# Slicing weights kept dense, transposed by head pairs and placed block-diagonally by DMA; first graph stages in halves; new stage order

## The diff under test

The softmax weights stay dense in `sw` (128 x 8 heads x 64). GpSimd alone divides, all 128 rows. The slice sums use matmuls of 64 rows instead of 128. Two heads are transposed at a time: 4 transposes in one bank instead of 8 in two. ScalarE copies the 128x512 result to `swp`, and four DMAs of SyncE per tile place it into `swT`, which GpSimd has zeroed (8 memsets of 128x1024). The output bias no longer enters by a matmul of three bf16 parts; it is loaded on all rows and GpSimd adds it to X once per group (Xb), and the small ScalarE and VectorE steps that split it (P3) are gone. In the first group the A stages run on halves of two tiles in two PSUM banks, and x arrives in two loads. All five lists of the stage order are new.

```diff
@@ last part @@
 PE Fb
-                                         m.swbd[t % 2][:, h, b, :], m.fx[t % 2][:, h, :], start=True, stop=True)
+                        last = pe.matmul(b_st[h // 4][rows, (h % 4) * HPW:(h % 4 + 1) * HPW], m.sw[t % 2][rows, h, :],
+                                         m.fx[t % 2][rows, h, :], start=True, stop=True)
 PE Ft
-                for h in range(HEADS):
-                    last = pe.transpose(b_st[h // 4][:, (h % 4) * P:(h % 4 + 1) * P],
-                                        m.swbd[t % 2][:, h, :, :].rearrange("p b g -> p (b g)"), m.ident[:])
+                for k in range(KT):
+                    last = pe.transpose(b_st[0][:, k * P:(k + 1) * P],
+                                        m.sw[t % 2][:, 2 * k:2 * k + 2, :].rearrange("p h g -> p (h g)"), m.ident[:])
 PE Se
-                pe.wait_ge(s.swT, T + 1)
+                pe.wait_ge(q.swT_in, 64 * T + 64)
 PE Sg
-                pe.matmul(b_fin[:, 0:D], m.ones3[:], m.bias3[:], start=True, stop=False)
 ACT Ft
-                act.copy(m.swT[g % 2][t][:].rearrange("p (b h) c -> p b (h c)", b=2), m.banks[:, 2:4, :]).then_inc(s.swT, 1)
+                after(act, q.swT_in, 64 * (T - 1))
+                act.copy(m.swp[t % 2][:].rearrange("p k c -> p (k c)"), b_st[0][:]).then_inc(s.swp, 1)
 POOL
+            def Wz(g, t):
+                pool.memset(m.swT[g][t][:], 0.0).then_inc(s.zeroed, 1)
 POOL Fe
-                pool.tensor_tensor(m.swbd[t % 2][0:NODES, :, 0, :], by_head(m.em[t % 2][:])[0:NODES],
-                                   spread(m.rden[:])[0:NODES], ALU.mult).then_inc(s.swbd0, 1)
+                pool.tensor_tensor(m.sw[t % 2][:], by_head(m.em[t % 2][:]), spread(m.rden[t % 2][:]),
+                                   ALU.mult).then_inc(s.sw, 1)
+            def Xb(g):
+                pool.wait_ge(v.normed2, g + 1)
+                bias = m.out_b[:].rearrange("p (t o) -> p t o", t=1).to_broadcast([P, TPG, D])
+                pool.tensor_tensor(X[:, tiles_of(g), :], X[:, tiles_of(g), :], bias, ALU.add).then_inc(s.biased, 1)
 DVE Fe
-                dve.tensor_tensor(m.swbd[t % 2][NODES:, :, 1, :], by_head(m.em[t % 2][:])[NODES:],
-                                  spread(m.rden[:])[NODES:], ALU.mult).then_inc(s.swbd, 1)
 SP
+            def Ft(g, t):
+                T = TPG * g + t
+                sp.wait_ge(s.swp, T + 1)
+                sp.wait_ge(s.zeroed, T + 1)
+                after(sp, q.swT_in, 64 * T)
+                for side in range(2):
+                    for b in range(2):
+                        rows, heads = slice(side * SLICES, (side + 1) * SLICES), m.swT[g][t][:].rearrange("p (k s) c -> p k s c", s=2)
+                        sp.dma_start(heads[half_rows(b), :, side, half_rows(b)],
+                                     m.swp[t % 2][rows, :, half_rows(b)]).then_inc(q.swT_in, 16)
@@ first part, group 0, one stage of fifteen @@
-            def A3(g):
-                after(pe, s.normed, g + 1)
+            def A3(g, h=None):
+                pe.wait_ge(s.normed, upto(g, h))
...
-                for t in range(TPG):
-                    last = pe.transpose(bA[:, tok(t)], A.xh[:, t, :], m.ident[:])
-                last.then_inc(s.hT_ps, 1)
+                for t in span(h):
+                    last = pe.transpose(a_bank(h)[:, tok(t)], A.xh[:, t, :], m.ident[:])
+                last.then_inc(s.hT_ps, halves(h))
@@ new helpers @@
+def span(h):
+    return range(TPG) if h is None else range(HALF * h, HALF * h + HALF)
+        return psY[1] if h == 1 else bA          # a_bank(h)
@@ FIRST_ORDER, start of the tensor list @@
-    "tensor": """Hot-12 Hot-1 Hot-1 K1 A3 A4 Hot-7 A6 A7 A8 Hot-5 Warm-0 P0-0 Warm-1 Warm-2 A14 A15 Hot-2 H-0 ...
+    "tensor": """Hot-12 Hot-1 Hot-1 Hot-7 K1 A3-0 A3-1 A4-0 A4-1 A6-0 A6-1 A7-0 A7-1 A8-0 A8-1 Hot-5 Warm-0 P0-0 A14-0
+        A14-1 Warm-1 A15 Warm-2 Hot-2 H-0 ...
@@ LAST_ORDER, gpsimd @@
-    "gpsimd": """C1' Fe-0 Fe-1 Fe-2 Fe-3 C10' Fe-0' Fe-1' Pd-0 Fe-2' Fe-3' Sb-0 Pd-1 Sb-1 ...
+    "gpsimd": """C1' Fe-0 Fe-1 Wz-0 Fe-2 Wz-1 Fe-3 C10' Fe-0' Fe-1' Wz-2 Wz-3 Fe-2' Wz-0' Wz-1' Fe-3' Pd-0 Sb-0 Xb Xb'
+        Pd-1 Pd-2 Pd-3 Sb-1 ...
```

More of the change, by code:

```diff
@@ L100 @@
+    "sync": """K0 K1 W-0 K2 P0-0 P5-1 P5-0 P6-0 K3 W-2 W-1 W-3 P5-2 P1-0 W-4 P1-1 P5-3 P6-1 W-6 W-5 W-7 W-8 P6-2 P6-3""",
 }
@@ L136, in last_group, with tiles_in, columns, halves @@
     return g == GROUPS - 1
-def statistics(dve, X, buf, g, done):
-    for t in range(TPG):
+HALF = TPG // 2
+def span(h):
+    return range(TPG) if h is None else range(HALF * h, HALF * h + HALF)
+def tiles_in(h):
+    return slice(span(h).start, span(h).stop)
+def columns(h, width):
+    return slice(span(h).start * width, span(h).stop * width)
+def halves(h):
+    return 2 if h is None else 1
+def upto(g, h):
+    return 2 * g + (2 if h is None else h + 1)
+def statistics(dve, X, buf, g, h=None):
+    for t in span(h):
@@ L141, in statistics, with aggregate @@
         last = dve.bn_stats(buf.stats[:, t, :], X[:, TPG * g + t:TPG * g + t + 1, :])
[L142 to L147, removed]
+    return last
+def aggregate(dve, buf, h=None):
+    for t in span(h):
         last = dve.bn_aggr(buf.mv[:, t, :], buf.stats[:, t, :])
-    last.then_inc(done, 1)
-    after(dve, done, g + 1)
-    dve.tensor_scalar(buf.veps[:], buf.mv[:, :, 1], EPS, None, ALU.add).then_inc(veps, 1)
@@ L154, in normalise, with variances, inverse_roots @@
-def normalise(dve, X, buf, g, rstd, done):
-    after(dve, rstd, g + 1)
-    for t in range(TPG):
+    return last
+def variances(dve, buf, h=None):
+    at = tiles_in(h)
+    return dve.tensor_scalar(buf.veps[:, at], buf.mv[:, at, 1], EPS, None, ALU.add)
+def inverse_roots(pool, m, buf, h=None):
+    at = tiles_in(h)
+    return pool.tensor_tensor(buf.rstd[:, at], buf.veps[:, at], m.minus_half[:, at], ALU.pow)
+def normalise(dve, X, buf, g, h=None):
+    for t in span(h):
         last = dve.tensor_scalar(buf.xh[:, t, :], X[:, TPG * g + t:TPG * g + t + 1, :],
@@ L171, in pair_scores, with masked_scores @@
+def masked_scores(dve, buf, bank, neg, h=None):
+    at = tiles_in(h)
+    return dve.scalar_tensor_tensor(buf.em[:, at, :], buf.keep[:, at, :], neg,
+                                    bank[:, columns(h, NODES)].rearrange("p (t c) -> p t c", c=NODES),
+                                    ALU.subtract, ALU.add)
+def pair_scores(pe, bank, hT, source, target, h=None):
     of_graph = hT[:].rearrange("p (t b j) -> p b t j", b=2, j=NODES)
     for b in range(2):
-        pe.matmul(bank[b * NODES:(b + 1) * NODES, 0:TPG * NODES], target, of_graph[:, b], start=True, stop=False)
@@ L174, in pair_scores, with row_maxima @@
-    for t in range(TPG):
+        pe.matmul(bank[b * NODES:(b + 1) * NODES, columns(h, NODES)], target, of_graph[:, b, tiles_in(h)],
+                  start=True, stop=False)
+    for t in span(h):
         for b in range(2):
             last = pe.matmul(bank[half_rows(b), t * NODES:(t + 1) * NODES], hT[:, half_of_tile(t, b)], source, start=False,
-                             stop=(t == TPG - 1))
+                             stop=(t == span(h)[-1]))
     return last
[L181 to L184, removed]
+def row_maxima(dve, buf, h=None):
+    at = tiles_in(h)
+    return dve.tensor_reduce(buf.rowmax[:, at], buf.em[:, at, :], AX_X, ALU.max)
@@ L303, in C5 @@
         after(dve, v.leaky, g + 1)
-        row_maxima(dve, C, g, v)
+        row_maxima(dve, C).then_inc(v.rowmax, 1)
+        after(dve, v.rowmax, g + 1)
+        negated_maxima(dve, C).then_inc(v.negmax, 1)
     def C7(g):
@@ L354, in K0 @@
             def K0(_g):
-                load(X[:, tiles_of(0), :], dram.x[:, tiles_of(0), :], q.x0)
+                for h in range(2):
+                    load(X[:, tiles_in(h), :], dram.x[:, tiles_in(h), :], (q.x0, q.x0_b)[h])
                 for dst, src in ((m.W0T[:], dram.W0T), (m.a0[:], dram.a0), (m.W1T[:], dram.W1T), (m.a1[:], dram.a1)):
@@ L414, in _, with A1, A12 @@
         def _(pool):
[L415 to L421, removed]
+            def A1(g, h=None):
+                pool.wait_ge(s.veps, upto(g, h))
+                inverse_roots(pool, m, A, h).then_inc(s.rstd, halves(h))
+            def A12(g, h=None):
+                pool.wait_ge(s.veps2, upto(g, h))
+                inverse_roots(pool, m, A, h).then_inc(s.rstd2, halves(h))
             def W(_g, e):
@@ L566, in A3, with A4 @@
                     pe.wait_ge(k_.identity, 1)
-                for t in range(TPG):
-                    last = pe.transpose(bA[:, tok(t)], A.xh[:, t, :], m.ident[:])
-                last.then_inc(s.hT_ps, 1)
-            def A4(g):
-                after(pe, s.hT, g + 1)
+                for t in span(h):
+                    last = pe.transpose(a_bank(h)[:, tok(t)], A.xh[:, t, :], m.ident[:])
+                last.then_inc(s.hT_ps, halves(h))
+            def A4(g, h=None):
+                pe.wait_ge(s.hT, upto(g, h))
@@ L573, in A4, with A6 @@
                 pe.wait_ge(k_.scaled, 4)
```

(153 more changed lines are left out.)

219 lines of the change are left out of this document (92 added, 127 removed).

## The program it belongs to

```python
x = x + gat0(layernorm(x), adj)        # scores s1[i]+s2[j], mask, softmax over j, att @ Wh, elu
x = x + moe(layernorm(x))              # a shared and 8 routed experts (top 2), 128 -> 512 -> 128, gelu
x = x + gat1(layernorm(x), adj)        # the same with leaky_relu, softmax over i, gelu
x = x + slices(layernorm(x))
# slices(x): 8 heads of 64
fx = heads(x @ W_fx.T + b_fx);  xm = heads(x @ W_x.T + b_x)
sw = softmax((xm @ W_slice.T + b_slice) / temperature, axis=-1)      # node -> 64 slices
st = einsum('bhnc,bhng->bhgc', fx, sw) / (sw.sum(2) + 1e-05)
ot = hydra(st)       # in projection, conv, two scans with decay, gate, rms norm, out projection
out = einsum('bhgc,bhng->bhnc', ot, sw);  return out @ out_w.T + out_b
```

## The kernel as it stood

| | before |
|---|---|
| time, median of 3 runs | 320.87 us (319.75 to 321.16) |
| span of the profiled execution, slowest core | 318.2 us |
| TensorE busy | 290.8 us (91%) |
| VectorE busy | 240.3 us (76%) |
| ScalarE busy | 204.1 us (64%) |
| GpSimd busy | 100.0 us (31%) |
| mean granted TensorE clock, core 0 | 0.979 of full |
| zeroing of `swbd` on VectorE | 4 memsets of 485 ns |
| copy to `swT` on ScalarE, 128x1024 | about 1,010 ns a tile |

### Its profile

How to read it: one execution, slowest core, us unless ns; L and a number is a source line. 1 busy time by engine, 2 the same in 40 slices (tenths; PEclk the granted TensorE clock), 3 DMA queues, 4 the chain that set the end, 5 groups by cost and what they waited for, 6 DMA issues and landing times.

```text
span 318.2 us, 7439 instructions; the slowest of 8 cores (314.7 to 318.2 us)
## 1 busy us (share of the span) xinstructions
PE 290.8 (91%) x2881; PEld 190.3 (60%) x2919; DVE 240.3 (76%) x608; ACT 204.1 (64%) x359; POOL 100.0 (31%) x113
## 2 busy tenths in 40 slices
PE   7696998998999999997798799999999999999996
PEld 3453664775767668774375355585565465766564
DVE  5287858997988686987987799983979974599420
ACT  1407999999999999995266366885156564323331
POOL 5423724275001000564305032140090225543210
PEclk9989797999999999999999799999999999999999
DMA  6840872204200000100000000000000000000000
GB/s 140 196 148 0 207 236 68 66 7 170 77 2 2 0 3 3 34 2 2 0 0 3 2 0 19 3 8 0 2 1 19 0 7 12 16 10 3 8 12 16
DMA packets 8618, 12.00 MB, mean 38 GB/s; under 512 B 3771, under 2 KB 5317, under 8 KB 8582
## 3 DMA queue, kind: packets, MB, share of 16 engines
q1 hardware_dynamic: 8582, 11.51, 13.2%
HBM read 10.62 MB, written 0.52 MB: 35 GB/s over the span
## 4 chain that ended last, share of the span: by engine, by line
PE 32%; DVE 12%; issue 5%; POOL 2%; ACT 1%; SPq 1%; DMA 1%; ACTq 0%; POOLq 0%; DVEq 0%
PE banks L1066 6%; PE banks L1067 6%; PE banks L1065 5%; PE banks L1251 2%; PE banks L1294 2%; PE banks L1308 2%; POOL swbd L1432 1%; PE banks L1231 1%; PE banks L1268 1%; PE banks L1200 1%; DVE cv L1557 1%; DVE rowmax_d L1465 1%; SPq L1650 1%; PE banks L1130 1%; DVE em_d L1470 1%
## 5 line engine op out<-in xcount | busy, mean ns | idle before, releaser
L651 ACT ACTIVATE g_hi<-banks,b 128x512 bf16<-128x512 f32 x72 | 51.1, 710 | 3.4 <-PE banks L531 3.0
L752 DVE TENSOR_TENSOR g_lo<-banks,g_hi 128x512 bf16<-128x512 f32 x72 | 46.4, 683 | 9.1 <-ACT banks L652 8.8
L542 PE MATMUL banks<-w_hi,g_hi 128*128 128x128 bf16 x288 | 49.2, 219 | 0.5 <-DVE g_lo L752 0.5
L652 ACT ACTIVATE banks<-banks,b 128x512 f32<-128x512 f32 x72 | 49.5, 688 | 0.0
L544 PE MATMUL banks<-w_hi,g_lo 128*128 128x128 bf16 x288 | 49.2, 219 | 0.0
L543 PE MATMUL banks<-w_lo,g_hi 128*128 128x128 bf16 x288 | 49.2, 219 | 0.0
L542 PEld LDWEIGHTS banks<-w_hi,g_hi 128*128 128x128 bf16 x288 | 28.1, 98 | 2.2 <-DVE g_lo L752 0.7
L530 PE MATMUL banks<-h2lo,w_hi 128*128 128x512 bf16 x72 | 28.5, 396 | 1.0 <-issue 0.3
L543 PEld LDWEIGHTS banks<-w_lo,g_hi 128*128 128x128 bf16 x288 | 28.1, 98 | 1.5
L531 PE MATMUL banks<-h2hi,w_lo 128*128 128x512 bf16 x72 | 28.6, 397 | 0.0
L544 PEld LDWEIGHTS banks<-w_hi,g_lo 128*128 128x128 bf16 x288 | 28.1, 98 | 0.0
(11 more groups left out here) (301 smaller groups left out, 706.1 us busy)
## 6 DMA issues: line engine op xcount, KB each, us to landing
w_stage<-in_experts SPq DMA_DIRECT2D x9, 512.0 KB, 4.3
inw_stage<-in_in_wT SPq DMA_DIRECT2D x4, 584.0 KB, 5.4
wo_stage<-in_hy_outT SPq DMA_DIRECT2D x4, 256.0 KB, 6.1
X<-in_x SPq DMA_DIRECT2D x2, 256.0 KB, 4.4
out_x<-X SPq DMA_DIRECT2D x8, 64.0 KB, 1.6
adj_a<-in_adj SPq DMA_DIRECT2D x1, 256.0 KB, 3.3
W_x<-in_W_x SPq DMA_DIRECT2D x1, 256.0 KB
adj_c<-in_adj SPq DMA_DIRECT2D x1, 256.0 KB, 6.0
```

Of the source, the lines that this page charges most:

```text
L542: pe.matmul(out, m.g_hi[e % 3][:, k, tok(t)], m.w_hi[:, e, d], start=(k == 0), stop=False)
L651: act.activation(m.g_hi[e % 3][:, k, :], psH[k][:], ACT.Gelu, bias=bias)
L652: act.activation(psH[k][:], psH[k][:], ACT.Gelu, bias=bias).then_inc(c.gelu, 1)
L752: dve.tensor_tensor(m.g_lo[e % 3][:, k, :], psH[k][:], m.g_hi[e % 3][:, k, :], ALU.subtract).then_inc(p.lo, 1)
```

## Timing with the edit

New time over old: 0.9723, so faster.

The kernel after the change takes 311.53 us (311.12 to 312.15, 4 runs) beside 320.77 us before in the same comparison: a ratio of 0.9723, 95% interval 0.9688 to 0.9757, 9.2 us less.

A forecast was written before the change was run, and what follows sets the result against it. Bounds: a dependent chain until about 30 us, TensorE and VectorE together in slicing, TensorE alone from 210 us. Gains 2.5 + 3.5 + 2.5 = 8.5 us give 312.4 us, range 307.0 to 319.0.

The forecast's parts named there:

- The start: First group's attention: halves let VectorE work on one half while TensorE and ScalarE have the other; gain 2.5 us.
- Slicing: 150 to 210 us: VectorE loses 7.5 us, TensorE 3.5 us for eight tiles; they share the stretch, gain 3.5 us.
- From the last transpose on: From 210 us: eight bias matmuls save about 1.2 us, beside 1.3 for three tiles' transposes, 2.5 in all.
- Placement by DMA: Placing slicing weights: off the path, as its reader comes tens of microseconds later.
- The strongest way to end slower: Slicing: GpSimd's full multiply takes twice 1,544 ns, eight memsets ahead of the next multiply; 324 us; chance of slower 0.07.

## Afterwards

### Why the prediction was right, and which steps were not

The main cause of the 9.2 us is the slicing stretch, from the last expert to the last transpose of slicing weights, which shrank from 71.1 to 61.2 us. VectorE no longer does half of every division, TensorE transposes half as often, and the new lists of the last part let both use the freed time. By experiment, from the last expert to the end: the new lists alone gave 0.7 us, the dense work alone 4.9 us, both together 11.5 us. Two pieces of the work were put back one at a time in the new kernel. Splitting the division over two engines again cost 4.1 us (315.33 us), doubling the transposes about 2.6 us (313.9 us, with an uncertainty of its own of some 2 us); in the slicing stretch they cost 4.4 and 2.1 us. The forecast of 312.4 us met 311.5 us by luck: its term for the start was 5.8 us too high and its term for slicing 5.1 us too low.

The start. The forecast: halves let VectorE work while TensorE and ScalarE have the other half, 2.5 us. This step failed; the start lost 3.3 us up to the last expert. With halves and the old lists the first expert started at 26.4 us instead of 27.3, but at the last expert 0.3 us was left, which is less than the cores of one kernel differ, and two kernels with the old lists, one with halves and one with whole groups, had spans of 305.1 and 305.4 us (medians of cores 4 to 7). The new lists of the first part turned this into a loss: with halves kept and only the old lists put back the kernel was 2.5 us faster than the changed one (ratio 0.9646 instead of 0.9723). The step took idle VectorE time in a 10 us stretch as free to use, and did not follow the new lists of loads and casts. On core 0 ScalarE now waits 4.07 us for a weight load ahead of its graph copies, and VectorE 2.77 us for the x of the second group. TensorE has a granted clock of 0.51 from 20 to 30 us, the lower of its two levels almost throughout, and started the first expert up to 3.1 us after its input was ready (0.06 us in the kernel before), still busy with fillers. Of the 8.19 us of TensorE that the forecast called mostly fillers, 3.6 us were fillers and 2.2 us weight preparation; no term rests on that.

That these levels are 1.2 and 2.4 GHz is stated by the Trainium skill in "TensorE: Matmul & The Clock Gate", What's actually happening. The trace agrees: on core 0 of the changed kernel the first expert's products started 0.42 us apart at the low clock, and 0.22 us apart once the granted clock was 1.00.

Slicing. The forecast: VectorE loses 7.5 us, TensorE 3.5 us, they share the stretch, so 3.5 us, and with 1.3 us for three tiles' later transposes 4.8 us up to the last of them. That both engines have less to do there was right, and the term was mis-sized: 9.9 us. The 1.3 us were counted twice, since 3.5 us is the price of all eight tiles, and on core 0 only two tiles were transposed from 209.8 us on. Taking the smaller of two shared savings treats the engines as if one were always hidden behind the other. They wait for each other in turn: of the 9.9 us, 4.7 us were less work of TensorE and 5.2 us less idle time of it (8.5 to 3.3 us). With the division split again TensorE's work stayed within 0.8 us and its idle time rose to 6.9 us. The part that needs the new lists, 5.9 us, was not in the sum at all: with dense work in the old lists TensorE was busy 6.90 of 10 us from 165 us on and its clock fell to 0.83 in the next 10 us, with the new lists 8.74 and then 10.00 at full clock.

GpSimd's multiply. The forecast: all rows take about as long as half of them did, 1,544 ns. It took 1,042 ns. The 1,544 ns were not the price of 64 rows but of running beside VectorE's own half. With the split put back into the new kernel it was 1,542 ns again, and in the new kernel other GpSimd multiplies of 128x512 took about 1,040 ns with VectorE idle and 1,455 to 1,529 ns beside VectorE instructions with two inputs in SBUF.

The Trainium skill, "SBUF — State Buffer", Who interferes with whom, states that VectorE with two SBUF inputs contends with a GpSimd instruction that reads SBUF, and that one blocks the other for a whole instruction. By that rule GpSimd, if it lost, would have waited out VectorE's multiply, 1,042 + 689 = 1,731 ns; the traces agree in kind, with 500 ns lost instead of 689.

From the last transpose on. The forecast for this stretch was 1.2 us for eight bias products; measured 2.2 us (100.3 to 98.1). The bias alone does not explain it: with dense work and without the bias product, but with the old lists, this stretch was still 99.9 us in a kernel of 317.83 us and 101.0 us in one of 316.05 us. What divides the 2.2 us was not tested.

Placement by DMA. The forecast: off the path. Right in the changed kernel, but a condition was missing. In a kernel with dense weights in the old lists and zeroing late in GpSimd's, ScalarE waited 3.82 us for a transfer and the time was 324.64 us.

The strongest way to end slower, GpSimd's multiply at twice 1,544 ns with zeroing ahead of it, did not occur: the multiply got shorter, and the new lists put zeroing where GpSimd otherwise waits for VectorE. The eight memsets took 0.95 us each, 7.6 us in all.

### What to carry to other kernels

Where two engines hand work to each other, remove work and rewrite the order together, then measure both alone: here order gave 0.7 us, work 4.9 us and both 11.5 us. A new instruction on an idle engine is not free by its duration, since 2.7 us of GpSimd zeroing beside VectorE's normalisation made that 2.2 us longer, with a fall of TensorE's clock behind it, and zeroing in another place left the normalisation at 1.11 us. When a list is reordered, read which load each early instruction waits for: here new lists of the first part, with casts moved ahead of copies and the second group's x loaded later, cost more than halves gained.

### What the runs showed of the hardware

- A GpSimd multiply of 64 rows took about 1,540 ns beside a VectorE multiply of the same 512 columns with both inputs in SBUF, in two kernels (1,542 and 1,544 ns); of 128 rows with VectorE on other work it took 1,042 ns. Other multiplies of 128x512 took about 1,040 ns, and 1,455 to 1,529 ns beside VectorE instructions with two inputs in SBUF; such an instruction that began behind GpSimd's took 1.42 us instead of 0.69.
- VectorE's four normalisations of 128x128 (SBUF to SBUF) took 1.11 us together, and 3.30 us beside three GpSimd memsets of 128x1024 (2.73 us). The section of the Trainium skill named above ("SBUF — State Buffer", Who interferes with whom) counts `tensor_scalar` among the operations that can take the shared pair of ports; the trace agrees, the delay of 2.19 us being most of the memsets' 2.73.
- Placing one tile's slicing weights takes four transfers of 64 KB in pieces of 256 bytes; each landed in 2.1 us (median), and SyncE needed about 0.6 us to issue each.
- The granted clock stayed at 0.50 for some 10 us at the start of the changed kernel, on core 0 from about 20 to 30 us, although TensorE counted as busy for 11.52 of the 12 us from 18 us on.
